# Projection before a selective scan: narrow matmul groups between dense passes, first taps moved, input weights in two parts, and a reordered turn into the scan

**Profiler page.** One profiled execution on the slowest core, in us unless ns is written; L12 is line 12 of the kernel. 1 busy time (PEld: TensorE's weight loads), 2 busy tenths in 40 slices (PEclk: granted clock), 3 DMA queues, 4 the chain that ended last, 5 costly groups with the idle time before them and its releaser, 6 DMA issues. The chain is left out here.

```text
span 596.8 us, 9247 instructions
## 1 busy us (share of the span) xinstructions
PE 563.2 (94%) x2995; PEld 457.8 (77%) x2995; DVE 443.2 (74%) x986; ACT 279.5 (47%) x686; POOL 122.8 (21%) x189
## 2 busy tenths in 40 slices
PE   5989998999999989999999999989997898999995
PEld 4766666878888878888888888878874676777774
DVE  6996698359889414556646666668899999999994
ACT  2665877776788443212111112347774444444431
POOL 4130001045445131110110110105881011000000
PEclk9998999699999999999999999999998899999998
DMA  8300101000000075000000000011100000000000
GB/s 293 133 2 19 35 15 40 22 24 7 6 7 0 2 260 132 2 1 0 1 1 1 1 0 1 3 37 40 38 2 0 10 9 19 18 18 9 19 18 26
DMA packets 21394, 18.92 MB, mean 32 GB/s; under 512 B 12008, under 2 KB 20584, under 8 KB 20968
## 3 DMA queue, kind: packets, MB, share of 16 engines
q1 hardware_dynamic: 20920, 18.36, 9.6%
q10 hardware_dynamic: 432, 0.03, 0.1%
HBM read 16.04 MB, written 2.34 MB: 31 GB/s over the span
## 5 line engine op out<-in xcount | busy, mean ns | idle before, releaser
L909 PE MATMUL ps<-xnT,w_fc 128*128 128x256 f32 x512 | 112.8, 380 | 0.0
L909 PEld LDWEIGHTS ps<-xnT,w_fc 128*128 128x128 f32 x512 | 96.5, 190 | 12.7
L1655 PE MATMUL ps<-w_fc,scores 128*128 128x352 f32 x256 | 81.5, 473 | 3.0 <-issue 3.0
L1655 PEld LDWEIGHTS ps<-w_fc,scores 128*128 128x128 f32 x256 | 48.6, 195 | 29.8 <-issue 5.3
L1152 ACT ACTIVATE xs<-ps 128x512 f32<-128x512 f32 x32 | 19.1, 597 | 95.8 <-PE ps L909 75.7
L1265 DVE SCALAR_TENSOR_TENSOR fold<-xpad,conv_w,fold 128x256 f32<-128x256 f32 x120 | 50.8, 479 | 2.4 <-ACT fold L1054 1.6
L1674 PE MATMUL ps<-u_res,hT 128*128 128x256 f32 x192 | 45.9, 390 | 3.8 <-DVE scores L1894 2.8
L1674 PEld LDWEIGHTS ps<-u_res,hT 128*128 128x128 f32 x192 | 37.5, 196 | 11.8 <-issue 3.0
L792 PE MATMUL ps<-xnT,fold 128*128 128x256 f32 x160 | 37.9, 383 | 1.8 <-DMA fold<-in_w_in 1.1
L792 PEld LDWEIGHTS ps<-xnT,fold 128*128 128x128 f32 x160 | 29.7, 192 | 8.8 <-issue 3.0
L799 PE MATMUL ps<-fold,xnT 128*128 128x512 f32 x64 | 33.5, 652 | 0.0
(11 more groups left out here) (302 smaller groups left out, 1202.7 us busy)
## 6 DMA issues: line engine op xcount, KB each, us to landing
zs<-in_ffn_w SPq DMA_DIRECT2D x1, 2112.0 KB, 10.9
x_res<-in_x SPq DMA_DIRECT2D x8, 256.0 KB, 7.8
w_fc<-in_w_fc SPq DMA_DIRECT2D x1, 2048.0 KB, 10.0
xnT<-in_ctxT SPq DMA_DIRECT2D x8, 256.0 KB, 3.1
xs<-in_ctx SPq DMA_DIRECT2D x16, 128.0 KB, 3.0
xs<-in_ctxT SPq DMA_DIRECT2D x8, 256.0 KB, 3.1
out<-scores SPq DMA_DIRECT2D x16, 128.0 KB, 1.7
fold<-in_w_in SPq DMA_DIRECT2D x2, 580.0 KB, 6.8
```

The lines of the kernel that those rows point to most:

```text
L909: last = pe.matmul(bank[half + r][:, i * S:(i + 1) * S], m.w_fc1[:, kk, col:col + P], m.xnT[:, b, kk * S:(kk + 1) * S], start=(kk == 0), s ...
L1655: last = pe.matmul(bank[1 + j][:, 0:HALF], xT[:, p, k * P:(k + 1) * P], m.w_gu[:, k, j * HALF:(j + 1) * HALF], start=(k == 0), stop=(k == ...
```

**Timings so far.**

| | before |
|---|---|
| median of 3 runs | 595.84 us |
| profiled execution, its own time | 599.18 us |
| its span in the profile | 596.8 us |
| TensorE (PE) busy | 563.2 us, 94% |
| VectorE (DVE) busy | 443.2 us, 74% |
| ScalarE (ACT) busy | 279.5 us, 47% |
| mean granted TensorE clock | 0.977 |
| granted clock, 56 to 60 us | 0.59 |
| granted clock, 108 to 120 us | 0.50 |
| first batch's channels begin on TensorE | 10.38 us |
| first mix of the scan begins | 123.09 us |

**Task.**

```python
x = x + attn(layernorm(x), ...)            # below
x = x + xattn(layernorm(x), ctx, ctx, ...) # its gates need sums over ctx
x = x + ffn(layernorm(x), ...)

# attn, up to the scan
zxbcdt = x @ in_proj_w.T                   # 256 -> 512 (z) + 640 (xBC) + 8 (dt)
z, xBC, dt_raw = ...
xBC = silu(conv1d(xBC, conv_w, 4 taps, causal, per channel) + conv_b)
xs, Bm, Cm = ...                           # 512, 64, 64 channels
dt = softplus(dt_raw + dt_bias)
dA = exp(dt * -exp(A_log))
# scan: h = h * dA + dt*xs (x) B;  y = h . C   (in chunks of 128 tokens)
y = rms((y + D * xs) * silu(z)) @ out_proj_w.T
# the gates of the cross attention
ig = concat(q, ctx, ctx) @ igate_w.T + igate_b     # fg likewise
```

**Modification.**

- In steps 2 to 5 the 16 narrow matmuls of the time steps are split into four groups, each between dense passes.
- The first tap of batches 0, 1 and 2 is done by ScalarE, and that of batches 6 and 7 by VectorE; before, ScalarE did it for batches 6 and 7 and VectorE for the others.
- The input weights are loaded in two parts: the columns of xBC and dt behind the second batch of x, the columns of z behind the third.
- The context sums are issued batch by batch in steps 5 to 9 (batch 5 also in step 9), and those of batches 6 and 7 later together; before, they were issued for three and four batches in a row around the first decays, and that of batch 7 later.
- Both z passes of the last batch stand between its first two groups of decays. Before the second batch's decays in step 10 stand four 128 x 512 passes whose result is not used (`keep_dense`), and the second turning of the last batch's xs comes later.
- VectorE clips the exponents of the first batch of the scan (`first_exponents`), and ScalarE does its exponentials after its last silu of the projection.

```diff
@@ -489,7 +489,10 @@
     SCAN, MLP = 9, 18
     STEPS = MLP + B + 3
     PAD = CONV - 1
-    TAPPED = 6
+    TAPPED = (0, 1, 2)
+    ROWS_FIRST = (3, 4)
+    conv_steps = lambda b: sum(NCH * (PAD - 1 if i in TAPPED else PAD) for i in range(b))
+    taps_before = lambda b: NCH * sum(1 for i in TAPPED if i < b)
     ORDER = [4, 0, 1, 2, 3]
     PAIRS = KM // 2
     flat = lambda t: t.rearrange("p t h -> p (t h)")
@@ -554,8 +557,8 @@
     ROWS_IN = 4 * 16
     PAIR_OF_ONES = 1.0 + 0x3F80 * 2.0 ** -23
     PAIR_OF_MINUS_ONES = -(1.0 + 0xBF80 * 2.0 ** -23)
-    CTX_SUMS = B - 1
-    CTX_FIRST = 3
+    CTX_SUMS = B - 2
+    CTX_STEP = 5
     CTX_AT = 3 * P
 
 
...
@@ -613,7 +616,10 @@
             sp.dma_start(m.x_res[:, here, :], src[:, here, :]).then_inc(x_in[b], 16)
             if b == 1:
                 for kk in range(KD):
-                    sp.dma_start(w_in[:, kk, :], m.a["w_in"][:, kk, :]).then_inc(s["w_in_in"], 16)
+                    sp.dma_start(w_in[:, kk, DI:], m.a["w_in"][:, kk, DI:]).then_inc(s["w_in_in"], 16)
+            if b == 2:
+                for kk in range(KD):
+                    sp.dma_start(w_in[:, kk, 0:DI], m.a["w_in"][:, kk, 0:DI]).then_inc(g["w_z_fc2_in"], 16)
         for dst, name in LATER:
             sp.dma_start(dst[:], m.a[name]).then_inc(s["later_in"], 16)
         for phase in COUNTS:
@@ -621,8 +627,9 @@
 
         def load_ctx(b):
             sp.wait_ge(s["z_ps"], C * (b + 1))
+            after(sp, g["ctx_in"], 16 * b)
             sp.dma_start(m.xnT[:, b, :].rearrange("p (k t) -> p k t", k=KD), m.a["ctxT"][:, :, b * S:(b + 1) * S])\
-              .then_inc(g["ctx_in0"] if b < CTX_FIRST else g["ctx_in1"] if b < CTX_SUMS else g["ctx_in2"], 16)
+              .then_inc(g["ctx_in"], 16)
 
         for b in range(4):
             load_ctx(b)
@@ -637,7 +644,8 @@
                     load_ctx(b)
             after(sp, s["seg_ps"], 2 * (n - 1))
             if n == 6:
-                load_ctx(B - 1)
+                for b in range(CTX_SUMS, B):
+                    load_ctx(b)
             for half in range(2):
                 src = rows_dram[n * NH:(n + 1) * NH, 3 * half:3 * half + 3, :].rearrange("h k t -> k h t")
                 to = 6 * half
...
@@ -764,14 +772,13 @@
         def turned_u(b, kk):
             return m.xnT[:, b, kk * S:(kk + 1) * S]
 
-        def time_steps(j):
+        def time_step(n):
             pe.wait_ge(s["w_in_in"], 16 * KD)
-            pe.wait_ge(s["uT_ready"], 2 * j + 2)
-            for n in range(4 * j, 4 * j + 4):
-                for kk in range(KD):
-                    last = pe.matmul(bank[7][:, n * NH:(n + 1) * NH],
-                                     turned_u(n // C, kk)[:, (n % C) * P:(n % C + 1) * P],
-                                     w_in[:, kk, DIN - NH:DIN], start=(kk == 0), stop=(kk == KD - 1))
+            pe.wait_ge(s["uT_ready"], n // C + 1)
+            for kk in range(KD):
+                last = pe.matmul(bank[7][:, n * NH:(n + 1) * NH],
+                                 turned_u(n // C, kk)[:, (n % C) * P:(n % C + 1) * P],
+                                 w_in[:, kk, DIN - NH:DIN], start=(kk == 0), stop=(kk == KD - 1))
             last.then_inc(s["dt_ps"], 1)
 
         def sum_steps():
@@ -794,6 +801,7 @@
                 last.then_inc(s["xbc_ps"], 1)
 
         def rows(b, c):
+            pe.wait_ge(g["w_z_fc2_in"], 16 * KD)
             after(pe, s["z_saved"], C * b + c - 1)
             for kk in range(KD):
                 last = pe.matmul(bank[3 + c][:], turned_u(b, kk)[:, c * P:(c + 1) * P], w_in[:, kk, 0:DI],
@@ -815,24 +823,24 @@
                 last = pe.transpose(bank[5][:, k * P:(k + 1) * P], xF[:, b % 2, k, c * P:(c + 1) * P], m.ident[:])
             last.then_inc(s["xsT_ps"], 1)
 
-        def ctx_sums(first, end, arrived):
-            pe.wait_ge(g[arrived], 16 * (end - first))
+        def ctx_sums(b, saved):
+            pe.wait_ge(g["ctx_in"], 16 * (b + 1))
             pe.wait_ge(s["weights_summed"], 1)
-            pe.wait_ge(s["g_saved"], B - 1)
-            for b in range(first, end):
-                for c in range(C):
-                    at = CTX_AT + (C * b + c) * 2 * XH
-                    for k in range(KD):
-                        pe.matmul(bank[6][:, at:at + 2 * XH], m.xnT[:, b, k * S + c * P:k * S + (c + 1) * P],
-                                  m.gate_kv[:, k, :], start=(k == 0), stop=(k == KD - 1))
+            pe.wait_ge(s["g_saved"], saved)
+            for c in range(C):
+                at = CTX_AT + (C * b + c) * 2 * XH
+                for k in range(KD):
+                    pe.matmul(bank[6][:, at:at + 2 * XH], m.xnT[:, b, k * S + c * P:k * S + (c + 1) * P],
+                              m.gate_kv[:, k, :], start=(k == 0), stop=(k == KD - 1))
 
         def ctx_sums_last():
-            pe.wait_ge(g["ctx_in2"], 16)
+            pe.wait_ge(g["ctx_in"], 16 * B)
             pe.wait_ge(s["decays_kept"], 1)
-            for c in range(C):
+            for n in range(C * CTX_SUMS, T):
+                at, c = (n - C * CTX_SUMS) * 2 * XH, n % C
                 for k in range(KD):
-                    last = pe.matmul(bank[7][:, c * 2 * XH:(c + 1) * 2 * XH],
-                                     m.xnT[:, B - 1, k * S + c * P:k * S + (c + 1) * P], m.gate_kv[:, k, :],
+                    last = pe.matmul(bank[7][:, at:at + 2 * XH],
+                                     m.xnT[:, n // C, k * S + c * P:k * S + (c + 1) * P], m.gate_kv[:, k, :],
                                      start=(k == 0), stop=(k == KD - 1))
             last.then_inc(g["ctx_last"], 1)
 
@@ -849,6 +857,11 @@
                     last = pe.matmul(bank[half][:, h * P:(h + 1) * P], stationary[:, r, cols], moving[:, r, cols],
                                      start=True, stop=True)
                 last.then_inc(s["seg_ps"], 1)
+
+        def keep_dense(times):
+            for _ in range(times):
+                pe.matmul(bank[3][:], m.ident[:], m.w_out[:, 0:2, :].rearrange("p k n -> p (k n)"), start=True,
+                          stop=True)
 
         def mix(b, c):
             n, p = C * b + c, b % 2
...
@@ -958,35 +971,48 @@
         for k in range(STEPS):
             b = k - SCAN
             if k < SCAN + 1:
+                tiles = range(4 * (k - 2), 4 * (k - 1)) if 2 <= k < 6 else None
                 on(channels, k - 2, [0, 1, 2])
-                if k == 3:
-                    rows(0, 0)
-                    rows(0, 1)
+                if tiles:
+                    time_step(tiles[0])
+                if k in ROWS_FIRST:
+                    rows(k - 3, 0)
+                    time_step(tiles[1])
+                    rows(k - 3, 1)
+                    time_step(tiles[2])
                 on(turn_u, 2 * k - 2)
-                if k > 3:
+                if k not in ROWS_FIRST:
                     on(rows, k - 3, 0)
+                    if tiles:
+                        time_step(tiles[1])
                 on(channels, k - 2, [3, 4])
+                if tiles and k not in ROWS_FIRST:
+                    time_step(tiles[2])
+                if k >= CTX_STEP:
+                    ctx_sums(k - CTX_STEP, k - 3)
+                if k == SCAN:
+                    ctx_sums(CTX_SUMS - 1, k - 3)
                 on(score, k - 3)
                 on(turn_u, 2 * k - 1)
                 on(turn_x, k - 3, 0)
-                on(time_steps, k - 2, n=4)
                 if k == 7:
                     sum_steps()
-                if k > 3:
+                if k not in ROWS_FIRST:
                     on(rows, k - 3, 1)
+                if tiles:
+                    time_step(tiles[3])
                 on(turn_x, k - 3, 1)
                 on(decays, b, 0)
                 if b == 0:
-                    ctx_sums(0, CTX_FIRST, "ctx_in0")
+                    rows(B - 1, 0)
+                    rows(B - 1, 1)
                 on(decays, b, 1)
                 continue
             if k == SCAN + 1:
-                rows(B - 1, 0)
-                ctx_sums(CTX_FIRST, CTX_SUMS, "ctx_in1")
+                turn_x(B - 1, 0)
                 score(B - 1)
-                turn_x(B - 1, 0)
-                rows(B - 1, 1)
-                turn_x(B - 1, 1)
+                pe.wait_ge(s["z_saved"], T)
+                keep_dense(4)
             on(fc1, k - MLP, 0)
             on(fc1, k - MLP, 1)
             on(turn, b - 2, 0)
@@ -996,6 +1022,8 @@
             on(project_out, b - 2, 0)
             on(decays, b, 1)
             on(mix, b - 1, 1)
+            if k == SCAN + 1:
+                turn_x(B - 1, 1)
             on(project_out, b - 2, 1)
             if b == 3:
                 ctx_sums_last()
@@ -1050,7 +1078,7 @@
         def first_tap(b, k):
             n, ch = NCH * b + k, ORDER[k]
             act.wait_ge(s["xpad_ready"], n + 1)
-            act.wait_ge(s["silu_ready"], NCH * (b - 1))
+            after(act, s["silu_ready"], NCH * (b - 1))
```

(70 more changed lines are left out.)

**Outcome.** The kernel now needs 1.3% less time.

The changed kernel takes 588.36 us (587.12 to 588.97, four runs) against 596.5 us for the kernel before (595.16 to 598.67, four runs): 0.9866 of the time, 95% interval 0.9840 to 0.9892. In the two profiled executions the span falls from 596.8 to 586.6 us.

What follows compares the result with a forecast made beforehand. Prediction: TensorE bounds the kernel before the scan, except first steps held back by VectorE; the turn loses most. Terms -3 - 1.6 - 1.5 + 5.6 + 0.9 - 10.2 = -9.8 take 595.8 to 586.0 us, range 581.0 to 591.0.

Steps and rivals of the forecast that it cites:

- The turn: Turn into the scan: falls from 19.7 to about 9.5 us, 10.2 less, with 9.2 us of work at full clock.
- The four dense passes: In the turn: four added dense passes on TensorE, counted together with two gate passes, scores and decays, at 1.9 us.
- The scores with the turning of xs: In the turn: scores and turns stay there, counted at 1.7 us of TensorE at full clock.
- three groups of decays: In the turn: three groups of decays stay there, counted at 1.8 us of TensorE at full clock.
- The gain should last: Behind the turn: TensorE stays bound there, so the gain should last to the end; 595.8 becomes 586.0 us.
- 5.6 + 0.9 us added elsewhere: Moved context sums: six batches cost 5.6 us in steps 5 to 9, the seventh 0.9 us later, all on TensorE.
- The projection: Before the scan: gains of 3, 1.6 and 1.5 us, against 5.6 us paid for six batches of context sums.
- 3 us early (with the earlier weights) and 1.5 us late: Projection: VectorE relieved of early first taps, 3 us with earlier weights; ScalarE relieved in the last two batches, 1.5 us.
- The late waits of 3.0 us for xF: Last two batches of the projection: TensorE waited 3.0 us in three places for first taps; 1.5 us counted as gain.
- The clock around the narrow time steps: Projection: 16 narrow groups, spread between dense passes, should not lower the clock; the low stretch gives back 1.6 us.
- The rival: Steps 5 to 9 and turn: narrow context groups lower the clock, turn stays at half clock, about 607 us; slower 0.03.

**Why the prediction was right, and where its steps were not.**

The forecast was 586.0 us, 581 to 591, and faster; the kernel takes 588.36 us, 0.9866 [0.9840, 0.9892] of the 596.5 before.

**The main cause is the projection ahead of the scan, where TensorE waits less and meets less low clock: some 5.6 us. The new turn, with the sums moved, brings 2.0 us.** Four kernels that hold ever more of the change show it, each as a share of the kernel before on its own chip. The context sums alone moved: 1.0046. The new order of the turn and the dense passes added: 0.9963, or 592.07 us. The weights in two parts, the z passes of batch 1 ahead of the turning of u (the normalised rows) and the spread time steps added as well: 0.9874, or 586.42 us on the same chip as the one before it. The first taps too: 0.9866. From the second to the third the projection ends at 99.33 instead of 105.14 us in the profiles: TensorE's idle time from 7 us on falls from 6.7 to 3.6 us, and its busy time from 91.5 to 88.8 us, at a clock of 1.00 instead of 0.98.

**The two profiles of the kernel before and the changed one put the weight elsewhere, and each is a single execution.** Between them the span falls by 10.2 us, almost all in the turn. TensorE idles 6.1 us less over the whole span (33.6 to 27.5), of which 6.0 come before the end of the projection. By estimate the time lost to low clock is (1 - 0.977) x 596.8 = 13.7 us before and (1 - 0.988) x 586.6 = 7.0 us after, 6.7 us less, and against that stand four added passes of 3.7 us. The profiled execution before was a late one (599.18 us, where the median is 596.5) with its turn at half clock. The context sums of six batches, 5.7 us by their records, changed places and are no gain by themselves.

**The turn (said to fall from 19.7 to about 9.5 us): right in the sum.** It takes 9.75 us, at clock 1.00 instead of 0.65. The terms were off. The four dense passes were put at 1.9 us and take 3.70: a row of the timeline marked "x4" holds two f32 passes, not four, since each is recorded twice. The scores with the turning of xs were put at 1.7 us and take 1.4, three groups of decays at 1.8 and take 1.3, counted from start to start, because the records overlap. Taken apart: 19.7 us were 6.9 of lost clock (0.35 x 19.7), about 6.5 of sums, and 6.3 of the rest; 9.75 us are 6.0 of the rest and 3.7 of dense passes. The sums went elsewhere, the dense passes came in, and what the turn won in this pair of profiles is the clock.

**"The gain should last": right in the trace, too strong for the median.** The first mix came 11.7 us earlier and the end 10.2 us. But the prediction took one profile, with the turn at half clock, for every execution. Of 38 executions of the kernel before, four met a mean clock of 0.991 and took 591.6 to 592.8 us. With the new turn and the moved sums alone, on the old projection, the kernel took 592.07 us against 594.07, ratio 0.9963 [0.9932, 0.9994], and at clock 0.991 it took 590.4 to 592.1 us: no gain to be seen there. This step was too strong: 10.2 us less in the turn, against 5.6 + 0.9 us added elsewhere, left a net gain of 3.7 us on paper, and 2.0 us were measured.

**The projection (said to gain 3 + 1.6 + 1.5 = 6.1 us and to pay 5.6 for the sums): right in size, for the wrong reasons.** The three edits besides the taps gained 5.6 us. In the profiles of the kernel before and the changed one the end of the projection moved by -1.8 us, where the terms add up to -0.5. That the whole came so close is in part luck, since the terms below err both ways.

- The first taps were given 3 us early (with the earlier weights) and 1.5 us late. With the taps alone put back, the kernel took 586.4 us, ratio 0.9874 [0.9827, 0.9922]: no loss. The wait that they were to remove, 2.4 us for normalised rows at 37 us, has two remedies in this change: VectorE relieved of the taps, and the z passes of batch 1 issued ahead of the turning of u. With the z passes alone put back it took 585.7 us, ratio 0.9816 [0.9786, 0.9846], and the wait was at most 0.6 us. Either remedy suffices; with both taken back (and the load and the time steps too) the wait of 2.4 us is there again, and the idle time of the projection is 98.14 - 91.49 = 6.7 us instead of 4.0.
- The late waits of 3.0 us for xF (the convolved channels that TensorE turns) mostly went away without the taps: the context sums fill them. With the sums alone moved on the kernel before, they were down to 0.4 us, and the projection took 94.6 us from the first channels (9.56 to 104.20) against 93.0 (10.38 to 103.41): 1.6 us longer for 5.7 us of work, its idle time down from 10.0 to 6.1 us. The prediction charged the full 5.6 us. This was the largest error in a term, and it offset the terms that were credited too much.
- The clock around the narrow time steps was given 1.6 us. In the profile the stretch is gone, but with the groups in a row again the ratio was 0.9838 [0.9795, 0.9880], no worse than the changed kernel's, and two executions at clock 0.994 took 585.4 us. It is not shown as a gain by itself.
- The weights in two parts let the first channels begin at 9.1 to 9.4 us; in one part they began between 9.6 and 10.4 us in four profiles. With one part the kernel took 589.4 us, ratio 0.9869 [0.9837, 0.9900], which doesn't tell it from the changed kernel; in the trace the two parts are worth 0.5 to 0.7 us.

**The rival (low clock from narrow groups in five steps, 607 us): not seen in the changed kernel.** Between the dense passes of steps 5 to 9 the sums ran at clock 1.00 in every profile in which the time steps were spread as well. With the time steps in a row, one execution of 594.75 us had a gate pass of 3.58 us instead of 1.88 right behind the 16 records of sums of the last step, so one piece of the rival can happen.

**What makes the new turn possible is the order on ScalarE.** With only the sums moved, the old order kept the turn at 17.05 us, TensorE busy for 11.2 of them, and the kernel took 598.5 us, ratio 1.0046 [1.0025, 1.0067]. With the new order and the dense passes added the ratio was 0.9963. In the new order ScalarE does all silus of the projection first, loads one table (1.28 us) and then does the exponents, while VectorE clips them. The trace of the kernel before has a load at 104.27 us and one at 110.16 us ahead of the first mix. The Trainium skill, page "ScalarE: Activation LUTs", section "What ACT_TABLE_LOAD costs", puts a switch of tables at 1.28 us for the load and 1.38 us more for a drain. The traces here agree with the load; of the drain they show nothing: with the load at 106.40 us and 1.28 us long, the next activation starts at 107.69 us.

**And dense work ahead of the first mix keeps that mix at full clock.** In the profile without the four dense passes the turn was 1.3 us shorter, then the clock fell to 0.57 from 108 to 120 us, the first mix took 3.21 us instead of 1.95, and the kernel took 590.6 us, ratio 0.9908 [0.9876, 0.9941], which overlaps the changed kernel's 0.9866 [0.9840, 0.9892]. The Trainium skill, page "TensorE: Matmul & The Clock Gate", section "Why this matters for your kernels", advises against idle gaps between bursts of matmuls. That kernel's trace fits the advice: 2.0 us of idle stand right ahead of the fall. But a gap alone doesn't settle it: the same wait of 2.43 us in the projection was followed by a gate pass of 3.00 us with the sums alone moved, and by one of 1.88 us, at full clock, in the kernel before. And the turn of the kernel before is not covered by the advice: TensorE was busy 19.68 of 19.70 us there, and the clock fell.

**What stays open.** Each of the four parts of the projection was undone alone, and none alone makes the kernel slower beyond the intervals; three of them together carry 5.6 us (586.42 us with the taps alone put back, 592.07 with all four put back; the new turn stands in both). That the taps and the z passes stand in for each other follows from the wait in the traces; the pair alone was not run. How much of the 5.6 us is the load and how much the spread time steps is not shown either. Nor were the four dense passes put into the kernel before by themselves, so how the gain of the new turn divides between them and ScalarE's order is open. The changed kernel itself was not run beside the experiments; it is compared with them by its ratio.

**What to carry to other kernels.**

Before work is moved away from a busy stretch, ask what else sets the length of that stretch: here the sums left and the time stayed, until the other engine's order was changed too (a turn of 19.7 us, 17.05 with the sums gone, 9.75 with the new order). Small work put into existing waits costs less than its duration, here 1.6 us for 5.7, so charge it against the waits. And where two edits aim at the same wait, only one of them can be paid for it; undo each alone, and both together, before crediting either. And before a gain read from two profiles is believed, see how much of it is clock: here the turn won 10 us between two profiles and 2.0 us, net of the sums, over 26 executions.

**What the runs showed of the hardware that was not expected.**

- The granted clock fell to 0.5 under a TensorE without idle time: in the kernel before from 108 to 121 us, behind rows of 8-column matmuls. With the sums put back into the new turn and no dense passes it was 0.86 over 13.4 us of unbroken busy time, and 0.53 in the 11 us behind. That the narrow matmuls are the reason fits both and was not isolated.
- The same wait of 2.4 us at the same place was followed by a low stretch in one kernel's profile (a gate pass of 3.00 us) and by full clock in two others (1.88 us).
- Whether it falls varies from execution to execution of one program: the kernel with the sums back in the turn took 586.1 us at a mean clock of 0.994 and 594.3 us at 0.974. One profile of a clock is one draw.
- A low stretch can stand at the very start: 12 records of the first channels took 4.11 us in one profile of the changed kernel and 2.75 in the profiles of kernels that differ from it only later.
